# Graph network on one core: the last chunk of the last linear layer, tile by tile

**Profile.** One profiled execution on the slowest core, in us unless ns is written; L12 is line 12 of the kernel. 1 busy time (PEld: TensorE's weight loads), 2 busy tenths in 40 slices (PEclk: granted clock), 3 DMA queues, 4 the chain that ended last, 5 costly groups with the idle time before them and its releaser, 6 DMA issues.

```text
span 823.7 us, 17013 instructions
## 1 busy us (share of the span) xinstructions
PE 762.4 (93%) x4832; PEld 601.4 (73%) x4832; DVE 504.9 (61%) x1323; ACT 443.0 (54%) x884; POOL 161.6 (20%) x275
## 2 busy tenths in 40 slices
PE   1787899989899998999999979999999999999797
PEld 1573577767677784665666649999999999999685
DVE  6848899899899521202212045665557677777684
ACT  1587888878789611100111125544455766665692
POOL 3500033433244322000006021700006100000400
PEclk9895799999999999999999999999999999999999
DMA  7100001111111143000002030000000100000053
GB/s 199 7 8 9 1 28 53 41 40 46 54 39 43 55 144 99 1 2 0 0 0 102 0 102 1 1 0 0 0 0 2 46 1 0 2 24 0 1 152 116
DMA packets 33119, 29.20 MB, mean 35 GB/s; under 512 B 8376, under 2 KB 31066, under 8 KB 33052
## 3 DMA queue, kind: packets, MB, share of 16 engines
q1 hardware_dynamic: 28038, 23.42, 9.6%
q10 hardware_dynamic: 5014, 5.04, 1.9%
HBM read 18.95 MB, written 9.49 MB: 35 GB/s over the span
## 4 chain that ended last, share of the span: by engine, by line
PE 72%; DVE 10%; issue 7%; ACT 3%; POOL 3%; DMA 2%; ACTq 1%; DVEq 1%; SPq 0%; POOLq 0%
PE ps L1329 33%; PE ps L1149 15%; PE ps L1155 6%; PE ps L1379 5%; PE ps L1240 5%; PE ps L1284 4%; DVE oh_key L910 3%; PE ps L1125 2%; ACT counts L638 2%; DVE ln_st L813 1%; PE ps L1178 1%; DMA feat_dram<-hl 1%; DMA x_dram<-xt 1%; POOL ln_tmp L497 1%; DVE oh_carry L907 1%
## 5 line engine op out<-in xcount | busy, mean ns | idle before, releaser
L1329 PE MATMUL ps<-act_hi,weights_in_counts 128*128 128x448 f32 x672 | 210.1, 367 | 6.0 <-issue 6.0
L638 ACT ACTIVATE counts<-ps 128x350 f32 x392 | 164.0, 490 | 28.7 <-PE ps L1243 18.1
L1155 PE MATMUL ps<-feat,counts 128*128 128x256 f16 (+1 forms) x1250 | 163.4, 272 | 1.0 <-issue 1.0
L1149 PE MATMUL ps<-counts,feat 128*128 (+1 forms) x700 | 136.4, 355 | 4.1 <-DMA feat<-feat_dram 2.5
L1329 PEld LDWEIGHTS ps<-act_hi,weights_in_counts 128*128 128x128 f32 x672 | 127.2, 189 | 16.6 <-issue 6.4
L1155 PEld LDWEIGHTS ps<-feat,counts 128*128 (+2 forms) x1250 | 109.7, 97 | 20.6 <-issue 1.6
L1149 PEld LDWEIGHTS ps<-counts,feat 128*128 128x128 f16 x700 | 67.9, 98 | 68.9 <-issue 5.5
L1240 PE MATMUL ps<-oh_key,oh_b 128*128 128x350 f16 x392 | 104.1, 334 | 15.1 <-ACT counts L638 9.6
L712 ACT ACTIVATE e_buf<-counts,bn_shift,bn_scale 128x448 f32 (+1 forms) x112 | 84.8, 757 | 55.7 <-DVE t_buf L1023 37.3
L704 ACT ACTIVATE counts<-ps,bias 128x448 f32 x28 | 17.8, 636 | 156.2 <-PE ps L1284 156.2
L910 DVE TENSOR_SCALAR oh_key<-iota_key,t_key 128x350 f16<-128x350 f16 x392 | 100.9, 320 | 0.0
(11 more groups left out here) (154 smaller groups left out, 941.1 us busy)
## 6 DMA issues: line engine op xcount, KB each, us to landing
weights_in_counts_<-in_L_gnn_W_dram SPq DMA_DIRECT2D x2, 2048.0 KB, 8.1
counts<-in_x_dram ACTq DMA_DIRECT2D x4, 768.0 KB, 7.2
xt<-in_x_dram SPq DMA_DIRECT2D x24, 128.0 KB
x_dram<-xt SPq DMA_DIRECT2D x24, 128.0 KB, 1.7
feat_dram<-hl SPq DMA_DIRECT2D x23, 128.0 KB, 1.9
last_rows<-x_dram SPq DMA_DIRECT2D x4, 384.0 KB, 3.6
last_rows<-x_dram SPq DMA_DIRECT2D x3, 512.0 KB, 4.6
out_dram<-last_rows SPq DMA_DIRECT2D x4, 384.0 KB
```

What stands on the lines that cost most here:

```text
L638: act.activation(counts[:, :, bass.ds(first, WIN)], ps[t % BANKS][:, 0:KEYS].rearrange("p (a w) -> p a w", w=WIN), ACT.Copy).then_inc(wind ...
L1149: pe.matmul(ps[6 + f][:, 0:w], feat1[:, s, part * D + f * P:part * D + (f + 1) * P], flat_counts[:, bass.ds(s * AW + col, w)], start=(s == ...
L1155: pe.matmul(ps[6 + b][0:w, 0:D], flat_counts[:, bass.ds(s * AW + tile * P, w)], feat[:, s, part * D:(part + 1) * D], start=(s == 0 and par ...
L1329: ins = pe.matmul(ps[bank + m][:, 0:DW], wt[l][:, k, cols], a[:, slot, :], start=(start and n == 0), stop=(stop and n == 2))
```

**Timings so far.**

| what | value |
|---|---|
| time, median of 3 runs | 824.24 us (823.23 to 824.49) |
| time of the profiled execution | 825.51 us |
| its span in the profile | 823.7 us |
| mean granted TensorE clock | 0.97 of full speed |
| busy: PE, weight load (PEld), DVE, ACT | 762.4, 601.4, 504.9, 443.0 us |
| share of the chain that ended last, PE line L1379 | 5% |
| last add of DVE (L1076) starts | 817.90 us |
| last store (L441) issued | 818.34 us |

**Reference program.**

```
h = elu(bn(h @ W1 + b1)); h = elu(bn(h @ W2 + b2)); h = elu(bn(h @ W3 + b3))
x1 = x + relu((agg + feat) @ weight1)
return x1 + (h @ W4 + b4)         # (3125, 512) @ (512, 256)
```

**Change tried.** The last chunk is computed by a function of its own, `out_end`: for each tile it runs all four input blocks before it goes on to the next tile. Every tile has a count of a new semaphore, `end_done`, and DVE adds a tile when it has come. The store of the three full tiles is split: the first two go out when both are added, the third when it is added. The store of the last 53 rows is as before.

```diff
--- before.py
+++ after.py
@@ -297,6 +297,7 @@
         act_used = {l: sem(f"act_used{l}") for l in (2, 3, 4)}
         prod = {l: sem(f"prod{l}") for l in (2, 3, 4)}
         x1_in = [sem("x1_in0"), sem("x1_in1")]
+        end_done = sem("end_done")
         o_done, o_sent = sem("o_done"), [sem("o_sent0"), sem("o_sent1")]
 
         waits_apart = sem("waits_apart")
@@ -435,11 +436,13 @@
             sp.dma_start(x1t[:, 0, 0:QT - 1, :], tiled["x1"][:, FULL - QT + 1:FULL, :]).then_inc(x1_in[0], 16)
             sp.dma_start(x1t[0:TW, 0, QT - 1, :], x1_dram[FULL * P:FULL * P + TW, :]).then_inc(x1_in[0], 16)
             out_store(DC // 2 - 1, 1)
+            sp.wait_ge(o_done, PAIR * (DC // 2 + 1) + 2)
+            sp.dma_start(tiled["out"][:, FULL - QT + 1:FULL - QT + 3, :], ot[:, 0, 0:2, :]).then_inc(o_sent[0], 16)
             sp.wait_ge(o_done, PAIR * (DC // 2 + 1) + QT - 1)
-            sp.dma_start(tiled["out"][:, FULL - QT + 1:FULL, :], ot[:, 0, 0:QT - 1, :]).then_inc(o_sent[0], 16)
+            sp.dma_start(tiled["out"][:, FULL - QT + 3:FULL, :], ot[:, 0, 2:QT - 1, :]).then_inc(o_sent[0], 16)
             sp.wait_ge(o_done, PAIR * (DC // 2 + 1) + QT)
             sp.dma_start(out[FULL * P:N, :], ot[0:REST, 0, QT - 1, :]).then_inc(o_sent[0], 16)
-            sp.wait_ge(o_sent[0], 16 * (DC // 2 + 3))
+            sp.wait_ge(o_sent[0], 16 * (DC // 2 + 4))
             sp.wait_ge(o_sent[1], 16 * (DC // 2 + 1))
 
 
@@ -1083,7 +1086,12 @@
             add_x1(DC // 2 - 1, 0, QT - 1)
             elu(4, DC, range(K3), half=0)
             add_x1(DC // 2 - 1, 1, QT)
-            add_x1(DC // 2, 0, QT, rows=TW)
+            dve.wait_ge(x1_in[0], 16 * (DC // 2) + 32)
+            dve.wait_ge(o_sent[0], 16 * (DC // 2) + 16)
+            for t in range(QT):
+                p = TW if t == QT - 1 else P
+                dve.wait_ge(end_done, t + 1)
+                dve.tensor_tensor(ot[0:p, 0, t, :], ps[4 + t][0:p, 0:D], x1t[0:p, 0, t, :], ALU.add).then_inc(o_done, 1)
 
 
         @block.tensor
@@ -1381,6 +1389,17 @@
                             ins.then_inc(act_used[4], 1)
                         elif k == K - 1:
                             ins.then_inc(prod[4], 1)
+
+            def out_end():
+
+                for t in range(QT):
+                    pe.wait_ge(o_done, PAIR * (DC // 2) + t + 1)
+                    p, at = TW if t == QT - 1 else P, t * P
+                    for k in range(K3):
+                        if t == 0:
+                            pe.wait_ge(act_ready[4], K3 * DC + k + 1)
+                        ins = pe.matmul(ps[4 + t][0:p, 0:D], act_in[:, k, at:at + p], w4[:, k, :], start=(k == 0), stop=(k == K3 - 1))
+                    ins.then_inc(end_done, 1)
 
             for l in (2, 3, 4):
                 pe.sem_inc(act_used[l], SLOTS)
@@ -1416,7 +1435,7 @@
             with pe.Fori(1, DC // 2) as j:
                 for b in range(2):
                     out_chunk(j, b, QT - 1 + b)
-            out_chunk(DC // 2, 0, QT, rows=TW)
+            out_end()
 
 
 # ---- launch: one core; inputs and outputs as the reference has them ----
```

**After the run.** The edit hardly moved the run time (-0.29%).

| | before | after |
|---|---|---|
| median of 17 runs | 825.03 us (823.23 to 827.09) | 823.13 us (820.97 to 824.25) |
| ratio | 1 | 0.9971 (95% interval 0.9962 to 0.9981) |
| profiled execution: time, span | 825.51, 823.7 us | 823.74, 821.8 us |
| start of the last ELU write | 810.23 us | 810.43 us |
| stretch A: from there to the issue of the last store | 8.11 us | 7.04 us |

The kernel became 0.29% faster (0.19 to 0.38%), some 2.4 us, and the prediction was 2.5. The medians alone lie 1.9 us apart; the ratio agrees with the means, 825.19 and 822.82 us. In the two profiles A gave 1.07 us and B 1.03; 0.20 was lost because the last ELU write started that much later, a difference that arises ahead of the change.

The account below looks back on a forecast made before the run. The prediction took the last chunk's TensorE work, add, store and landing to follow each other without slack. TensorE 0.9 plus store 1.6 gave 2.5 us less, from 824.2 to 821.7 us, range 820.6 to 823.3.

Parts of the forecast that it names:

- both mechanisms: Last chunk: fewer tile-width switches on TensorE, 0.9 us, and a last store that starts at once, 1.6 us.
- TensorE, predicted 7.2 us: Last chunk's matmuls: 16 x 0.43 + 0.35 = 7.2 us instead of 8.3, 1.1 us less; counted as 0.9.
- 0.2 off for doubts: Last chunk on TensorE: 1.1 us less, 0.6 if narrow matmuls keep part of their gap; counted 0.9.
- The wait for the last ELU write: Last chunk on TensorE: waits for the activations' last block may take 0.1 us back.
- A switch: Last chunk on TensorE: going to the 64-row tile and back costs 0.35 us in each of four rounds, afterwards once.
- Waiting of matmuls in one bank for each other: Last chunk: four matmuls in a row wait, 0.15 us for each of 32 passes, 4.8 us; 827.4 us; slower: 0.05.
- The store, predicted 1.6 us: Last 53 KB store: starts at once after the change, issue to landing some 3.0 us instead of 4.6, 1.6 us less.
- 53 KB by themselves land in some 3.0 us: Last store: judged from 64 KB stores that stood alone and landed in 3.1 and 3.5 us.
- the transfer to be 2.2 us: Last store: 53 KB trickle at some 24 GB/s from about 820.7 to 822.9; these 2.2 us stay.
- more than its 2.5 us would hardly come: End of the kernel: gain limited to 2.5 us, since the last tile still has matmuls, add and landing in a row.
- Ahead of it in the same queue stood the 384 KB store: Before the change, the last store, issued at 818.34, had the 384 KB store ahead, moving until 820.0.
- The splitting of the store: Third tile's 128 KB store is issued over 2 us before the last and done by then, so the last starts at once.

**Why the prediction was right, and where its terms were off.**

The main cause has two halves. With the tiles in turn, the third tile is finished and sent 1.86 us before the last tile instead of 0.57, so the last store no longer waits for the big one to leave the DMA engines: its data start 0.8 us behind its issue instead of 1.7. And TensorE changes the width of its tile once instead of in every round. The profile of the change shows 1.07 us less up to the issue of the last store (counted from the last ELU write, 8.11 to 7.04) and 1.03 us less from there to the end (5.36 to 4.33); the kernel was timed at 0.9971 of before (0.9962 to 0.9981), about 2.4 us.

The prediction, 2.5 us from 824.2 to 821.7, had both mechanisms, but two of its terms and two of its reasons were off. That the sum came so near is partly luck: TensorE gave 0.17 us more than was counted and the store 0.57 less, 2.1 in the profiles in place of 2.5. The median after, 823.13 us, is only just inside the range of 820.6 to 823.3; the prediction started from 824.24, the median of three runs, where 17 runs gave 825.03.

- TensorE, predicted 7.2 us for 16 matmuls instead of 8.3. Measured: 7.21 us. The prediction then took 0.2 off for doubts, and counted 0.9; the stretch gave 1.07. With the last tile made 128 columns wide in the old order, the gaps went and the stretch up to the last store fell by 0.97 us (8.11 to 7.14). So most of this gain is the width, not the order as such. The new order with the wide tile took 6.91: order is worth 0.23 us, and the one change of width that the new kernel keeps costs 0.13. The sum is 0.97 + 0.23 - 0.13 = 1.07. Of the two kernels with a wide tile, the weight loads of the old order have one gap, a wait of 0.36 us on an add of VectorE in the first round, and those of the new order none, so this wait is most likely the 0.23; that was not run by itself. The wait for the last ELU write that the prediction allowed 0.1 us for didn't come: the load row has no gap there. The Trainium skill (TensorEngine Tiling (Array Packing), Key Properties) says that changing the tiling mode drains TensorE. The traces agree in kind: a gap of 0.33 us in the weight loads ahead of the 64-column tile and 0.38 to 0.39 behind it, none with one width.
- A switch was put at 0.35 us once. A whole round, into the narrow tile and back, cost 0.35 (2.07 instead of 1.72), but the one switch that is left cost 0.13 us in time, though its gap is 0.33. So the third tile's store, which was to go out over 2 us before the last, went out 1.86 us before it.
- Waiting of matmuls in one bank for each other, the way to a slower kernel, put at 0.15 us for each of 32 passes without a row that says so: not there. 24 loads came every 0.215 us, as in the chunk before.
- The store, predicted 1.6 us: measured 1.03. This is the term that was mis-sized. The prediction said that 53 KB by themselves land in some 3.0 us, from stores of 64 KB that landed in 3.1 and 3.5. It took 3.6 us (817.47 to 821.1) to the last row, and 3.9 to the signal of its landing (821.42); before, these were 4.6 and 5.0. The prediction took the difference between a time to the last row (4.6) and landings (3.1 and 3.5), which are not the same measure. And it took the transfer to be 2.2 us, as it read the first 0.8 us of single rows as waiting; in all kernels with the 53 rows in one store the transfer takes 2.8 to 3.2 us. The stores of 64 rows were the wrong yardstick: in the trace of the kernel before most of their rows are through in 0.5 us, at up to 172 GB/s, where the 53 rows trickle at 20 to 26, and then a few of their rows follow one by one until 313.7. That they landed in 3.1 and 3.5 us comes from those stragglers, and that 3.0 lay so near to the 3.6 is luck. Traffic from 310 to 315 us, slices of 0.125 us, with the two 64 KB stores (issued at 310.64 and 311.32); the 131 is one packet of instructions:

```profile
GB/s 0 0 0 0 0 0 0 0 0 0 0 0 131 0 33 164 172 115 8 8 172 172 123 17 16 8 8 8 8 16 0 0 0 0 0 0 0 0 0 0
```

- Why 53 rows are slow: with 48 rows and 5 rows in two stores, behind the same big store, the time from the last part's first issue to the end fell from 5.36 to 3.05 us. The Trainium skill (DMA: Bandwidth & Descriptors, "Why a DMA increments its semaphore by 16 and not by 1") takes the number of DMA engines as the largest up to 16 that divides the outer dimension of both sides: 1 for 53 rows, 16 for 48. This run agrees: the trickle went when the row count could be divided, and the packets under 512 B rose from 17 to 37, by 16 for the 48 rows and 5 for the five in place of 1. The prediction held that more than its 2.5 us would hardly come and that the transfer of the last store stays; this store shows otherwise, with 0.9975 (0.9964 to 0.9986) in time and the order on TensorE untouched. Both changes together were not run.
- "Ahead of it in the same queue stood the 384 KB store": the delay was real, the queue wasn't its cause. With the last store issued from ScalarE's idle queue the time from issue to end stayed at 5.44 us (before 5.36). What it needs is that the big store has left the DMA engines: in the kernel before its first row starts 0.1 us behind the last packet of the big store, and from the other queue one row went in the last 0.1 us of the big store and the rest behind it. Which DMA engine moved which row the trace doesn't say.
- The splitting of the store, which the prediction gave a part ("the third tile's 128 KB store ... is done by then"): by the profiles not needed. With the order by tiles and one 384 KB store the time from issue to end was 4.32 us, with the split 4.33. In the old order the split alone gave 0.65 (5.36 to 4.71), as the first two tiles then went out 1.00 us ahead of the last store instead of 0.57.

What stays open: the times of whole kernels blur such gains. With the order by tiles but one store the profile's end was 2.1 us shorter, the time 0.9990 of before (0.9975 to 1.0005); with the wide tile in the old order the end was 0.8 us shorter, the time 1.0006 (0.9994 to 1.0019). The shares of the two causes, and that the split isn't needed, thus rest on profiles, each of one execution; only the sum, and the store of 48 and 5 rows, are shown by times as well.

**What to carry to other kernels.**

At the end of a kernel, order the work so that the last thing stored is small and everything bigger was sent long enough before it to have left the DMA engines: here 1.86 us of lead were enough for 384 KB, and 0.57 us were not. With that lead a split of the big store added nothing in the profile; without it another queue for the last store gave nothing either. Look at how many rows the last store has: 53 rows trickled for 2.9 us, mostly at 20 to 26 GB/s, and as 48 and 5 rows they took some 2.3 us off the end without any new order, as much in time as the whole change of order (0.9975 and 0.9971). Put tiles of another width next to each other on TensorE, or, where the rest of a bank may be overwritten, give them the width of the others: in the profile that took 0.97 us off four rounds, though the time didn't show it.

**What the runs showed of the hardware that was not expected.**

- A store from another, idle queue of the same core got through no earlier behind a big one: 5.44 us from issue to end, against 5.36 in the same queue.
- Within the store of 53 rows the rows left one after another, 0.04 us apart, and a few took 0.2 to 0.3 us each; 48 rows of the same size had no such trickle.
- The eight 64-column loads in a row took 1.49 us, eight of 128 columns 1.72, so half of the width saved some 0.2 us of the load stretch and gave the larger part of the 0.33 us gap back.
- The end moves by more than the change: the last ELU write began between 810.07 and 811.65 us in eight profiles, with the same instructions ahead of it. An early stretch differs in its granted clock. From 80 to 105 us the profiles of before, of the change and of the tile order with one store have these rows (busy us of PE, PEld, DVE, ACT, POOL, then PEclk, DMA share, GB/s):

```profile
80.00:105.00 25.00, 21.43 (x159) 12.97 (x158) 21.22 (x74) 20.46 (x50) 0.00 (x0) 0.71 0.00 1
```

```profile
80.00:105.00 25.00, 21.47 (x155) 12.83 (x156) 21.71 (x75) 20.41 (x49) 0.00 (x0) 0.70 0.00 1
```

```profile
80.00:105.00 25.00, 21.39 (x140) 12.05 (x139) 20.40 (x72) 19.30 (x47) 0.00 (x0) 0.62 0.00 1
```

The stretch runs partly at half and partly at full clock. With a mean of 0.62 of full speed 140 matmuls were done there instead of 155 to 159, and the counting stage's last matmul started at 282.2 us instead of 279.8 and 280.4. Four of the eight profiles had 0.60 to 0.63 and four 0.70 to 0.71; the four slower ones had the latest ELU writes (810.72 to 811.65, the others 810.07 to 810.51). What decides between the two is open.
